# Sends of pads moved to the sixth unit, routing by halves, output bias as two products, in a fused attention and expert kernel

**Profile.** The page is one execution under the profiler, slowest core; times in us unless marked ns, Lnnn a source line. Parts: engine busy times, 40 slices in busy tenths (PEclk is TensorE's granted clock), DMA queues, the critical chain, the costliest instruction groups (busy, mean ns, idle before and its releaser), DMA issues.

```text
span 831.8 us, 19098 instructions
## 1 busy us (share of the span) xinstructions
PE 730.2 (88%) x5548; PEld 695.0 (84%) x5549; DVE 431.8 (52%) x1145; ACT 383.6 (46%) x922; POOL 409.6 (49%) x388
## 2 busy tenths in 40 slices
PE   4894868798879976869999999999999999999991
PEld 4783857688869855649999999999999999999991
DVE  4673678789877869933333433334333333333330
ACT  4994856576757521103444344344434443443430
POOL 5137767273836366001554545545364553645544
PEclk9998889899989976989999999999999999999996
DMA  6355446475745444378998999999999998999973
GB/s 190 115 178 181 162 162 201 134 233 164 231 152 197 154 151 147 127 231 242 251 271 239 266 263 243 267 248 265 258 250 258 253 269 246 260 263 241 266 167 38
DMA packets 86721, 175.32 MB, mean 211 GB/s; under 512 B 10898, under 2 KB 42644, under 8 KB 86676
## 3 DMA queue, kind: packets, MB, share of 16 engines
q1 hardware_dynamic: 58404, 135.50, 51.5%
q0 software_dynamic: 27168, 37.70, 22.3%
q10 hardware_dynamic: 1104, 1.57, 0.5%
HBM read 120.28 MB, written 54.46 MB: 210 GB/s over the span
## 4 chain that ended last, share of the span: by engine, by line
PE 56%; issue 13%; POOL 10%; DMA 10%; DVE 7%; ACT 2%; SPq 1%; POOLq 0%; ACTq 0%; DVEq 0%
PE ps_y L1114 21%; PE ps_h L1114 21%; POOL rows_by_expert L552 8%; PE ps_x L1278 4%; PE ps_o L1114 3%; DMA out<-ys,token_u 3%; DMA xg<-rows_by_expert 3%; PE ps_kq L1114 2%; PE ps_g L1155 2%; PE ps_t L1203 1%; DMA xt<-in_L_attn_x 1%; DMA rows_by_expert<-xa,slot_u 1%; PE ps_o L1220 1%; DVE xr L928 1%; POOL rstd L483 1%
## 5 line engine op out<-in xcount | busy, mean ns | idle before, releaser
L587 POOL DMA_INDIRECT out<-ys,token_u x142 | 221.6, 1561 | 278.7 <-issue 107.1
L1114 PE MATMUL ps_y<-w2s,hts 128*128 x1704 | 220.9, 286 | 0.0
L1114 PE MATMUL ps_h<-xgs,w1b 128*128 128x256 f32 x1704 | 214.0, 282 | 3.3 <-DVE xgs L1085 3.3
L1114 PEld LDWEIGHTS ps_h<-xgs,w1b 128*128 128x128 f32 x1704 | 207.5, 190 | 4.2 <-DVE xgs L1085 3.6
L1114 PEld LDWEIGHTS ps_y<-w2s,hts 128*128 128x128 f32 x1704 | 208.2, 191 | 0.0
L552 POOL DMA_INDIRECT rows_by_expert<-xa,slot_u x124 | 131.8, 1063 | 61.8 <-issue 35.3
L1090 DVE SCALAR_TENSOR_TENSOR hts<-ps_h,hts 128x512 fp32r<-128x512 f32 x142 | 97.3, 685 | 112.1 <-ACT hts L729 112.0
L1114 PE MATMUL ps_kq<-wkq,xns 128*128 128x264 f32 (+1 forms) x768 | 116.9, 303 | 11.0 <-ACT logits L640 7.0
L735 ACT ACTIVATE ys<-ps_y,factor 128x256 f32<-128x256 f32 x142 | 59.6, 471 | 131.5 <-PE ps_y L1114 118.5
L1114 PEld LDWEIGHTS ps_kq<-wkq,xns 128*128 128x128 f32 x768 | 104.1, 196 | 18.5 <-issue 5.9
L729 ACT ACTIVATE hts<-ps_h 128x512 fp32r<-128x512 f32 x142 | 85.4, 602 | 43.9 <-PE ps_h L1114 43.9
(11 more groups left out here) (153 smaller groups left out, 722.0 us busy)
## 6 DMA issues: line engine op xcount, KB each, us to landing
w1b<-w_split SPq DMA_DIRECT2D x142, 512.0 KB, 5.7
xg<-rows_by_expert SPq DMA_DIRECT2D x71, 266.0 KB, 4.9
w_split<-w1p SPq DMA_DIRECT2D x32, 256.0 KB
xr<-in_L_attn_x SPq DMA_DIRECT2D x32, 256.0 KB, 3.5
out<-xr SPq DMA_DIRECT2D x32, 256.0 KB
xt<-in_L_attn_x SPq DMA_DIRECT2D x15, 512.0 KB, 3.8
wraw<-in_L_ffn_W SPq DMA_DIRECT2D x30, 256.0 KB, 3.0
out<-ys,token_u POOLq DMA_INDIRECT x142, 6.4
```

The source lines that it names most:

```text
L587: pool.indirect_dma_start(out_tokens, bass.IndirectOffsetOnAxis(ap=token_u[:, k, s:s + 1], axis=0), ys[:, k, s], None, compute_op=ALU.add) ...
L1114: ins = nc.tensor.matmul(out, stationary(s_), moving(m_), start=first and i == 0, stop=last and i == len(PASSES) - 1)
```

**Old kernel.**

| | before |
|---|---|
| median of 3 runs | 831.02 us |
| profiled execution, its own time | 833.58 us |
| its span | 831.8 us |
| TensorE matmul busy | 730.2 us (88%) |
| VectorE busy | 431.8 us (52%) |
| ScalarE busy | 383.6 us (46%) |
| GpSimd busy | 409.6 us (49%) |
| chain of waits, share of L552 (sends) on GpSimd | 8% |
| first gather of the second phase, on the chain | 365.81 us |

**Task.**

```python
xn = layernorm(x)
# attention
q, k, v = (xn @ W.T + b for each of q, k, v)          # heads of 16
q, k = elu(q) + 1, elu(k) + 1
kv = einsum('bthd,bthe->bhde', k, v)
denom = einsum('bthd,bhd->bth', q, k.sum(axis=1))
attn = (einsum('bthd,bhde->bthe', q, kv) / clip(denom, 1e-6)) @ Wo.T + bo
# experts
probs = softmax(xn @ Wg)                               # 8 experts
topw, topi = top_k(probs, 2); topw /= sum(topw)
h = relu(einsum('nd,edf->enf', xn, W1)); y = einsum('enf,efd->end', h, W2)
out = x + attn + einsum('ne,end->nd', combine(topw, topi), y)
```

**Change tried.** The pads move from unit 0 to unit 5, with `slot_base - region_base` taken into account in the rows that they fill. With that, a unit's sends have one semaphore instead of two. Top values and expert numbers are found for four tiles at a time, in slots 5 and 8 of the unit instead of 8 and 9; the weights follow one slot later, and ranks, row numbers and sends each come one slot earlier. ScalarE normalizes a coming group in slots 2 and 3 of a group (two tiles each) instead of slots 1, 2 and 3. The leftover of `ms` is taken one slot earlier (8 for 9). The output bias is added as one product of 256 columns ahead of each tile's products instead of one of 512 ahead of both.

```diff
+FRONT_UNIT = 5
         def sends(w):
-            return CHOICES * (UT - TILES) if w == 0 else CHOICES * UT
+            return ORDER_ROWS + CHOICES * (UT - SUB) if w == FRONT_UNIT else CHOICES * UT
             def send_list(w):
-                if w > 0:
+                if w != FRONT_UNIT:
                     return [(slot_u[:, w % 2, c, t:t + 1], t) for c, t in picks]
@@ gpsimd slots
-                elif w is not None and u >= 3:
-                    send(w, u - 3, 6)
-                if 0 <= at // UT - 2 < UNITS - 1 and u == 0:
-                    send(at // UT - 2, 5, 6)
+                elif w is not None and u >= 2:
+                    send(w, u - 2, 6)
@@ scalar, normalize
-                    w = n // 2 - 3
-                    if n == XRING:
-                        act.wait_ge(first_sent, 16 * FIRST_SENDS)
-                    else:
-                        unit_sent(act, w)
+                    unit_sent(act, n // 2 - 3)
-                    if t > 0 and n + 2 < GROUPS:
-                        normalize(n + 2, ((), (0,), (1, 2), (3,))[t])
+                    if t > 1 and n + 2 < GROUPS:
+                        normalize(n + 2, ((), (), (0, 1), (2, 3))[t])
@@ vector, slots of the loop
+                if w is not None and u == 0:
+                    top_half(w, 1)
+                    pick(w)
+                if s is not None and v == 8:
+                    rest_of_m(s)
+                if w is not None and u == (0 if last_unit else 1):
+                    weights(w)
-                if w is not None and u == (1 if last_unit else 3):
+                if w is not None and u == (1 if last_unit else 2):
                     slots(w)
-                if w is not None and not last_unit:
-                    if u == 0:
-                        top_values(w)
-                    if u == 1:
-                        top_experts(w)
-                        choose(w)
+                if at < TT and at % UT == 5:
+                    top_half(at // UT, 0)
@@ vector, slots(w), in the unit with pads
+                    nc.vector.tensor_tensor(front_past[:, :], slot_base[:, :], region_base[:, :], ALU.subtract)
+                    nc.vector.tensor_tensor(front_f[:, :, :], order (broadcast), front_past (broadcast), ALU.add)
@@ tensor, output_projection
-                nc.tensor.matmul(bank, ones_two[:, :], bo_both[:, :].unsqueeze(1).to_broadcast([2, 2, C]), start=True, stop=False)
                 for a_ in range(2):
+                    nc.tensor.matmul(bank[:, a_], ones_two[:, :], bo_both[:, :], start=True, stop=False)
@@ tensor, slots of the loop
-                if w is not None and u == (0 if w == UNITS - 1 else 2):
+                if w is not None and u == (0 if w == UNITS - 1 else 1):
                     ranks(w)
```

More of the change, by code:

```diff
@@ L175, in block_kernel @@
         order = sb(a, "order", [P, SUB])
+        front_past = sb(a, "front_past", [P, E])
         front_f = sb(a, "front_f", [P, SUB, E])
@@ L241, in block_kernel @@
             sem(n) for n in ("share_ready", "weights_made", "combine_written", "token_written"))
-        rank_ready, slot_made, base_moved, slot_picked, slot_summed, slots_ready, front_made, front_summed, fronts_ready = (
+        rank_ready, slot_made, base_moved, slot_picked, slot_summed, slots_ready, front_counted, front_made, front_summed, fronts_ready = (
             sem(n) for n in ("rank_ready", "slot_made", "base_moved", "slot_picked", "slot_summed", "slots_ready",
-                             "front_made", "front_summed", "fronts_ready"))
-        sent, first_sent = [sem(f"sent{k}") for k in range(3)], sem("first_sent")
+                             "front_counted", "front_made", "front_summed", "fronts_ready"))
+        sent = [sem(f"sent{k}") for k in range(3)]
         t_step, table_ready = sem("t_step"), sem("table_ready")
@@ L296, in block_kernel @@
         ORDER_ROWS = SUB * E
-        FIRST_SENDS = ORDER_ROWS + CHOICES * (TILES - SUB)
         def sends(w):
-            return CHOICES * (UT - TILES) if w == 0 else CHOICES * UT
+            return ORDER_ROWS + CHOICES * (UT - SUB) if w == FRONT_UNIT else CHOICES * UT
         def sent_through(w):
@@ L306, in unit_sent @@
         def unit_sent(eng, w):
-            if w == 0:
-                eng.wait_ge(first_sent, 16 * FIRST_SENDS)
             eng.wait_ge(sent[w % 3], sent_through(w))
@@ L534, in send_list @@
                 picks = [(c, t) for t in range(UT) for c in range(CHOICES)]
-                if w > 0:
+                if w != FRONT_UNIT:
                     return [(slot_u[:, w % 2, c, t:t + 1], t) for c, t in picks]
                 return ([(front_u[:, t, e:e + 1], t) for t in range(SUB) for e in range(E)]
-                        + [(slot_u[:, 0, c, t:t + 1], t) for c, t in picks if t >= SUB])
+                        + [(slot_u[:, w % 2, c, t:t + 1], t) for c, t in picks if t >= SUB])
             def send(w, part, parts):
@@ L547, in send @@
                     pool.wait_ge(xn_ready, UT * (w + 1))
-                    if w == 0:
+                    if w == FRONT_UNIT:
                         pool.wait_ge(fronts_ready, 1)
@@ L553, in send @@
                                             xa[:, (2 * w + t // TILES) % XRING, t % TILES, :], None
-                                            ).then_inc(first_sent if w == 0 and t < TILES else sent[w % 3], 16)
+                                            ).then_inc(sent[w % 3], 16)
             for at in range(SLOTS):
@@ L791, in over_experts, with top_half, pick, weights @@
                 return v.unsqueeze(2).to_broadcast([P, UT, E])
-            def top_values(w):
+            def top_half(w, half):
+                tiles = range(half * UT // 2, (half + 1) * UT // 2)
                 dve.wait_ge(route_consts, ROUTE_CONSTS)
-                dve.wait_ge(logits_copied, UT * (w + 1))
-                wait(dve, top_at, UT * w)
-                for t in range(UT):
+                dve.wait_ge(logits_copied, UT * w + tiles[-1] + 1)
+                wait(dve, at_copied, w)
+                wait(dve, top_apart, w)
+                for t in tiles:
                     nc.vector.max(out=gtop[:, t, :], in_=logits[:, w % 2, t, :]).then_inc(top_found, 1)
[L799 to L803, removed]
+                dve.wait_ge(top_found, UT * w + tiles[-1] + 1)
+                for t in tiles:
                     nc.vector.max_index(out=gidx[:, t, :], in_max=gtop[:, t, :], in_values=logits[:, w % 2, t, :]
                                         ).then_inc(top_at, 1)
+            def pick(w):
+                nc.vector.tensor_tensor(gdiff[:, :], gtop[:, :, 1], gtop[:, :, 0], ALU.subtract).then_inc(top_apart, 1)
+                dve.wait_ge(top_at, UT * (w + 1))
+                wait(dve, chosen_ready, CHOICES * w)
+                nc.vector.tensor_copy(gidx_f[:, :, :], gidx[:, :, 0:CHOICES]).then_inc(at_copied, 1)
+                dve.wait_ge(at_copied, w + 1)
+                wait(dve, slot_picked, CHOICES * w)
+                wait(dve, weights_made, CHOICES * w)
+                for c in range(CHOICES):
+                    nc.vector.tensor_tensor(chosen[:, c], expert_iota[:, :].unsqueeze(1).to_broadcast([P, UT, E]),
+                                            over_experts(gidx_f[:, :, c]), ALU.is_equal).then_inc(chosen_ready, 1)
+                dve.wait_ge(chosen_ready, CHOICES * (w + 1))
+                wait(dve, rank_ready, w)
+                nc.vector.tensor_tensor(either[:, 0:UT], chosen[:, 0], chosen[:, 1], ALU.add).then_inc(either_ready, 1)
+            def weights(w):
                 dve.wait_ge(top_exp, w + 1)
@@ L808, in top_experts @@
                 nc.vector.tensor_scalar(gden[:, :], gexp[:, :], 1.0, None, ALU.add).then_inc(den_made, 1)
[L809 to L816, removed]
                 dve.wait_ge(den_made, w + 1)
+                wait(dve, weights_made, CHOICES * w)
                 nc.vector.reciprocal(share[:, 0], gden[:, :]).then_inc(share_ready, 1)
-                dve.wait_ge(chosen_ready, CHOICES * (w + 1))
-                wait(dve, rank_ready, w)
-                nc.vector.tensor_tensor(either[:, 0:UT], chosen[:, 0], chosen[:, 1], ALU.add).then_inc(either_ready, 1)
                 dve.wait_ge(share_ready, 2 * w + 1)
@@ L834, in slots @@
             def slots(w):
+                front = w == FRONT_UNIT
                 dve.wait_ge(rank_ready, w + 1)
@@ L839, in slots @@
                                         slot_base[:, :].unsqueeze(1).to_broadcast([P, UT, E]), ALU.add).then_inc(slot_made, 1)
+                if front:
+                    nc.vector.tensor_tensor(front_past[:, :], slot_base[:, :], region_base[:, :], ALU.subtract).then_inc(front_counted, 1)
+                    dve.wait_ge(front_counted, 1)
+                    nc.vector.tensor_tensor(front_f[:, :, :], order[:, :].unsqueeze(2).to_broadcast([P, SUB, E]),
```

(19 more changed lines are left out.)

**Forecast.** GpSimd's queue of sends was taken to set the first phase's pace from about 55 to 120 us. From 831.0 us: less 20.2 (front waits), less 3 (ring waits), plus 1 (bias), about 809 us; range 801 to 820.

**Effect.** Change in run time: +1.6%.

The changed kernel takes 847.43 us (844.19 to 847.73, four runs), against 831.62 us for the kernel before in the same comparison: a ratio of 1.0161, 95% interval 1.0132 to 1.0191 (the quotient of the two medians alone is 1.019, 15.8 us). It is slower by between 1.3 and 1.9%, where a gain of some 22 us was forecast.

A forecast was written before the change was run, and what follows sets the result against it.

The forecast's parts named there:

- the 1 us that was allowed for the bias: Unit 5's dense stretch: splitting the bias adds a weight load and start per projection on TensorE, perhaps 1 us in all.
- the gain in front: First phase: 20.2 us off ScalarE's two waits, plus some 3 us from later units' shorter ring waits.
- GpSimd's sends set the pace in front: First phase, about 55 to 120 us: GpSimd's queue sets the pace, about 1.27 us per send, 28 in unit 0.
- 20.2 us of the 21.7 us that ScalarE waited: ScalarE's waits of 11.7 and 10.0 us behind units 0 and 1 nearly vanish, 1 to 2 us left.
- the shorter waits for the ring in later units: Units after the front: earlier sends should remove ScalarE's shorter waits for ring places, for some 3 us.
- 15.2 us of sends fit into unit 5: Unit 5: the twelve moved sends fit GpSimd's idle time (busy 21.75 of 38 us), about 1 us to spare.
- The way to end slower that was named: Five dense units: VectorE waits 5 us each for TensorE's ranks, giving 835 us; chance of slower 0.04.

**Why the prediction was wrong.**

The main cause of the slower time is the order of work on VectorE, and the second is the split bias. In the slot in which it routes a unit (one slot in eight) VectorE did the second half of the routing ahead of the leftovers of the queries, for which TensorE waits before its next transposes; in every second such slot it took the leftover of `ms` ahead of them too. (`ms` is the factor of the output projection. A leftover is the difference between a tensor and its rounded copy, with which TensorE multiplies as well.) With both put back behind them the kernel took 829.27 us instead of 847.43, 18.2 us less; with the bias as one product as well, 821.66 us, another 7.6 us. The pads, moved alone, were worth 10.4 us, and were outweighed by these. Of the 38.4 us between the forecast of 809 us and the measured time, the two causes make 24.8 (18.2, and 7.6 less the 1 us that was allowed for the bias). Most of the rest is the gain in front, forecast at 23.2 us: the kernel with neither cause was 12.7 us faster than the kernel before beside it.

- **That GpSimd's sends set the pace in front, and that fewer of them free it: right.** VectorE's sum of key and query parts, one for each tile of 128 tokens (a slot), comes 13.3 us earlier than before in slot 18 and 16.9 us earlier in slot 29. With the pads moved alone the kernel took 822.82 us instead of 833.24, and the gain lasted to the end of the first phase (12.6 us at its end).
- **Its size, 20.2 us of the 21.7 us that ScalarE waited: too large.** 1 to 2 us of waiting were to be left; 5.81 + 4.91 us were, and with the pads moved alone 1.63 + 7.98 us. In the changed kernel group 6 now waits for all sends of unit 0, the last of which stands behind the shift on GpSimd, and group 8 for those of unit 1. The forecast counted the sends taken away, and hardly the time in which the rest are issued and land.
- **Another 3 us from the shorter waits for the ring in later units: not seen as a gain.** No row was given for it. ScalarE's later waits for places, 1.89, 1.02 and 1.88 us before the change, are gone in the changed kernel, yet with both orders put back and one bias product, and the sends still a slot earlier, the time was that of the pads alone, within 1.2 us.
- **That 15.2 us of sends fit into unit 5: right.** With the pads moved alone the same sum comes 13.3 us earlier in slot 48, just ahead of unit 5's sends, and 13.2 us earlier in slot 63.
- **That splitting the bias costs perhaps 1 us: mis-sized, 7.6 us measured.** The row of TensorE's busy time was quoted, 35.24 of 38 us, and not taken at its word: there was little idle time that could take up what is added. A pair of tiles took 2.42 us instead of 2.03, and 32 pairs make 12.5 us, of which 7.6 us showed in the medians (8.4 us by the ratios); in the two profiled executions the second phase began 11.3 us apart (that with the split bias was the slowest of its ten).
- **That the new order of VectorE's work costs nothing: the step that failed.** The sum had no term for it. The diff was read for what moved between slots, not for what now stands ahead of what within a slot. The way to end slower that was named, VectorE waiting for TensorE's ranks for 5 us a unit, had the price of a unit about right (3.4 to 6.2 us were lost in each of four units) and the wait the wrong way round: VectorE waits no more for the ranks (7.4 us in all before the change), but TensorE waited for VectorE, 4.17 us before the transposes in slot 40 against 0.17 us before the change, and then ran at a granted clock of 0.52 for 6 us. The routing alone put back was worth 8.8 us, the leftover of `ms` alone 11.2 us.
- **The wait that grew most in the trace was not the cause.** VectorE waits 23.4 us for the exponential that the experts' weights need, against 1.1 us before, but when the weights were moved behind its other work the time fell by 2.8 us only, to 844.67 us. With both orders put back and the weights left in place the wait itself shrank to 5.4 us. So it is mostly the far end of the same loop: ScalarE was late because TensorE was, and TensorE because VectorE had been.

**What to carry to other kernels.**

When engines run one list of slots and each works in order, read a diff for what comes to stand ahead of the instruction that another engine waits for, even if the work is the same and the slot is the same: 1.9 us of small instructions and a 1.5 us wait for a third engine, put ahead of one such instruction, cost about 6 us a time here. Where an engine is as busy as TensorE was here (35.24 of 38 us), every instruction added to it is a term of the sum. And a long wait that is new in a trace may only be the echo of one two engines away: follow it back before pricing it, and test it by moving work rather than by its length.

**What the runs showed of the hardware.**

The small bias products cost more than their columns suggest. A bias product (two rows of weights, in the chain of waits above) of 512 columns holds TensorE 0.42 us and one of 256 columns 0.31 us, while the twelve products of 256 columns behind it take 1.61 us, 0.13 us each. Half the columns save 0.11 us of 0.42; and cutting the twelve into two groups of six makes them 0.90 + 0.91 us, 0.20 us longer together. The Trainium skill ("TensorE: Matmul & The Clock Gate", section "Wait — 56ns, not 53.3ns?") gives for back-to-back matmuls at full clock a start-to-start of the columns over 2.4 GHz plus about 2.5 ns. By that page, an estimate, 32 more products with the same columns in all would cost 0.08 us. These rows differ from it: products with 2 and with 128 rows of weights alternate here, and a pair of tiles takes 0.39 us more. Why the alternation costs this much no run here tells.

The clock made waits of a few us dearer. Idle times of about 2.8 us went either way; both rows are of the changed kernel:

```profile
133.71 1.07 PE L1126 MATMUL ps_t<-ident,xa 128*128 128x128 f32 x8 [2.83 <-DVE qs L924]
...
221.20 1.94 PE L1126 MATMUL ps_t<-ident,xa 128*128 128x128 f32 x8 [2.83 <-DVE qs L924]
```

The transposes alone do not show the whole price, since the clock can fall after them. These are windows behind the two waits, then one of the kernel with the leftover of `ms` put back, behind its wait of 1.96 us in slot 40 (columns as above; the granted clock is the third number from the end):

```profile
133.71:134.95 1.24, 1.24 (x10) 1.21 (x11) 1.17 (x2) 0.21 (x1) 0.00 (x0) 1.00 0.86 291
135.10:138.30 3.20, 3.20 (x15) 3.02 (x13) 1.06 (x2) 0.72 (x3) 0.00 (x0) 0.50 0.42 159
221.20:227.00 5.80, 5.80 (x23) 5.43 (x24) 2.38 (x4) 0.93 (x4) 0.00 (x0) 0.50 0.43 156
```

```profile
179.60:182.40 2.80, 2.80 (x13) 2.62 (x12) 1.83 (x2) 0.54 (x2) 0.00 (x0) 0.50 0.44 159
```

Read in windows of 1 us, the granted clock was at its lower level (1.2 GHz) for about 3.4 us after the first wait of 2.83 us, from 1.3 us behind its end, and for about 6.8 us after the second, from before its end. After 4.17 us of idle time it was low for about 6.8 us, after 1.96 us in the same slot for about 3.4 us. With both orders put back (a wait of 0.17 us) it stayed at 1.00 from 174.65 to 184.00 us. Equal waits thus had unequal prices, and a wait of this size can't be priced by its length alone.
